# Half-width unit matmuls, packed contexts and a VectorE tail in an eight-core transformer kernel

## The diff under test

1. Units Q, K, V, bo and Wo: every matmul that wrote 128 partitions is issued as two that write 64 each.
2. The normalised context goes to a staging tile `cs`, and small DMA copies (`sp_pack`) put its groups of 24 rows together, so that the contexts fill six chunks of 128 partitions. `Wo`, `AoT` and the projection `OP` shrink from eight chunks to six.
3. The residual preparation (`dve_hs`) of tiles 8 to 15 is moved: four after tile 7, four after tile 11.
4. The pieces of fc2_U are requested only when their block's transposes have landed.
5. The last block's residual is added by VectorE, and the last tile is multiplied, added and stored in two halves.

```diff
-    CN = [at("CN%d" % b, NP * TB, BF16, (40, 48, 56, 160)[b]) for b in range(NB)]
+    CN = [at("CN%d" % b, 6 * TB, BF16, (40, 48, 56, 160)[b]) for b in range(NB)]
+    cs = [at("cs%d" % b, TB, BF16, (46, 54, 62, 166)[b]) for b in range(NB)]
...
-    Wo = at("Wo", NP * D, BF16, 0)
+    Wo = at("Wo", 6 * D, BF16, 0)
...
-    AoT = at("AoT", 6 * 1024, BF16, 72)
+    AoT = at("AoT", 6 * 768, BF16, 72)
...
-    fill([(STEPS * 7, STEPS * 7 + 13, ("W", hc, h)) for hc in range(NP) for h in range(2)],
-         STEPS * 7, STEPS * 7 + 13, lambda g: 2.1)
+    fill([(STEPS * 7, STEPS * 7 + 13, ("W", hc, h)) for hc in range(6) for h in range(2)],
+         STEPS * 7, STEPS * 7 + 13, lambda g: 1.6)
...
-                m = pe.matmul(bank[:, :], w[:, 128 * c:128 * (c + 1)],
-                              x1T[j][:, TB * c:TB * (c + 1)], start=c == 0, stop=c == CH - 1)
+                for o in (0, 64):
+                    m = pe.matmul(bank[o:o + 64, :], w[:, 128 * c + o:128 * c + o + 64],
+                                  x1T[j][:, TB * c:TB * (c + 1)], start=c == 0, stop=c == CH - 1)
...
-                m = pe.matmul(bank[:, 0:384],
-                              x1T[t // 4][:, TB * c + 128 * (t % 4):TB * c + 128 * (t % 4 + 1)],
-                              vU[:, w0 + 384 * c:w0 + 384 * (c + 1)], start=c == 0, stop=c == CH - 1)
+                for o in (0, 64):
+                    x0 = TB * c + 128 * (t % 4) + o
+                    m = pe.matmul(bank[o:o + 64, 0:384], x1T[t // 4][:, x0:x0 + 64],
+                                  vU[:, w0 + 384 * c:w0 + 384 * (c + 1)], start=c == 0, stop=c == CH - 1)
...
-                m = pe.matmul(bank[:, :], AoT[:, 1024 * jc + 128 * p:1024 * jc + 128 * (p + 1)],
-                              oVp[jc][:, TB * h:TB * (h + 1)], start=jc == 0, stop=jc == 5)
+                for o in (0, 64):
+                    a0 = 768 * jc + 128 * p + o
+                    m = pe.matmul(bank[o:o + 64, :], AoT[:, a0:a0 + 64],
+                                  oVp[jc][:, TB * h:TB * (h + 1)], start=jc == 0, stop=jc == 5)
...
-        dve.tensor_tensor(CN[j][:, TB * p:TB * (p + 1)], CT[k % 2][:, :], rb[k % 2][:, :],
+        if p:
+            dve.wait_ge(d_pk[j], 16 * packs(p))
+        dve.tensor_tensor(cs[j][:, :], CT[k % 2][:, :], rb[k % 2][:, :],
                           ALU.mult)._wait_ge(c_rb, k + 1).then_inc(c_n, 1)
...
+    def pieces(p):
+        out = []
+        for q in range(4):
+            r0 = 96 * p + HQ * q
+            n = min(HQ, 128 - r0 % 128)
+            out.append((q, 0, r0, n))
+            if n < HQ:
+                out.append((q, n, r0 + n, HQ - n))
+        return out
...
+    def sp_pack(sp, k):
+        p, j = k // 4, k % 4
+        sp.wait_ge(c_n, k + 1)
+        for q, i, r, n in pieces(p):
+            sp.dma_start(CN[j][r % 128:r % 128 + n, TB * (r // 128):TB * (r // 128 + 1)],
+                         cs[j][32 * q + i:32 * q + i + n, :]).then_inc(d_pk[j], 16)
...
             if t % 4 == 0:
-                pe.wait_ge(c_n, 29 + b)
+                pe.wait_ge(d_pk[b], 16 * packs(NP))
...
-            for p in range(NP):
+            for i in range(6):
                 for h in range(2):
                     m = pe.matmul(bank[:, TB * h:TB * (h + 1)],
-                                  CN[b][:, TB * p + 128 * (t % 4):TB * p + 128 * (t % 4 + 1)],
-                                  Wo[:, D * p + TB * h:D * p + TB * (h + 1)],
-                                  start=p == 0, stop=p == NP - 1)
+                                  CN[b][:, TB * i + 128 * (t % 4):TB * i + 128 * (t % 4 + 1)],
+                                  Wo[:, D * i + TB * h:D * i + TB * (h + 1)],
+                                  start=i == 0, stop=i == 5)
...
-            if t >= 2 and t + 6 < NT:
-                dve_hs(dve, t + 6)
             if t in (7, 11, 15):
                 dve_op_rs(dve, t)
+            if t in (7, 11):
+                for i in range(1, 5):
+                    dve_hs(dve, t + i)
...
     def pool_f2u(pool, q):
         pool.wait_ge(o_pe, 4 * q + 4)
+        for i in range(4):
+            pool.wait_ge(d_tu[i], 16 * (q + 1))
...
+    def pe_v_last(pe):
+        pe.wait_ge(F3.kv, 14)
+        for h in range(2):
+            for c in range(CH):
+                m = pe.matmul(DB[3][:, TB * h:TB * (h + 1)],
+                              f3.KA[:, TB * c + 384:TB * c + 512],
+                              f3.wv(c)[:, TB * h:TB * (h + 1)], start=c == 0, stop=c == CH - 1)
+            m.then_inc(e_v, 1)
+
+    def dve_last(dve):
+        for n in range(12, 15):
+            tt = f3.tt[n % 2]
...
+            dve.scalar_tensor_tensor(tt[:, :], DB[2 * (n % 4) % 4 + 1][:, :], 0.5, f3.rt[n % 2][:, :],
+                                     ALU.mult, ALU.mult)._wait_ge(F3.v, n + 1).then_inc(F3.kv, 1)
+            dve.tensor_tensor(S[n][:, :], S[n][:, :], tt[:, :],
+                              ALU.add)._wait_ge(F3.kv, n + 1).then_inc(e_add, 1)
...
+        for h in range(2):
+            sl = slice(TB * h, TB * (h + 1))
+            dve.scalar_tensor_tensor(f3.tt[1][:, sl], DB[3][:, sl], 0.5, f3.rt[1][:, sl], ALU.mult,
+                                     ALU.mult)._wait_ge(e_v, h + 1).then_inc(e_kv, 1)
+            dve.tensor_tensor(S[15][:, sl], S[15][:, sl], f3.tt[1][:, sl],
+                              ALU.add)._wait_ge(e_kv, h + 1).then_inc(e_add, 1)
```

More of the change, by code:

```diff
@@ L329, in build_program @@
     d_oU, d_oV = sem("d_oU"), sem("d_oV")
+    d_pk = [sem("d_pk%d" % b) for b in range(NB)]
     d_s = [sem("d_s%d" % t) for t in range(NT)]
@@ L942, in pe_unit @@
             for jc in range(6):
-                m = pe.matmul(bank[:, :], oB[:, 128 * jc:128 * (jc + 1)],
-                              oVp[jc][:, TB * u[1]:TB * (u[1] + 1)], start=jc == 0, stop=jc == 5)
+                for o in (0, 64):
+                    m = pe.matmul(bank[o:o + 64, :], oB[:, 128 * jc + o:128 * jc + o + 64],
+                                  oVp[jc][:, TB * u[1]:TB * (u[1] + 1)], start=jc == 0, stop=jc == 5)
         else:
@@ L984, in dve_unit @@
         elif kind == "A":
-            m = dve.tensor_copy(AoT[:, 1024 * u[1] + TB * u[2]:1024 * u[1] + TB * (u[2] + 1)],
-                                bank[:, :])
+            dst = AoT[:, 768 * u[1] + 384 * u[2]:768 * u[1] + 384 * (u[2] + 1)]
+            m = dve.tensor_copy(dst.rearrange("p (g e) -> p g e", e=HQ),
+                                bank[:, :].rearrange("p (g e) -> p g e", e=32)[:, :, 0:HQ])
         elif kind == "ob":
@@ L1084, in dve_norm, with packs, sp_phase1 @@
             dve.wait_ge(d_sp[3], 16)
-        dve.tensor_tensor(CN[j][:, TB * p:TB * (p + 1)], CT[k % 2][:, :], rb[k % 2][:, :],
+        if p:
+            dve.wait_ge(d_pk[j], 16 * packs(p))
+        dve.tensor_tensor(cs[j][:, :], CT[k % 2][:, :], rb[k % 2][:, :],
                           ALU.mult)._wait_ge(c_rb, k + 1).then_inc(c_n, 1)
     last_step = [step_of(k // 4, k % 4, 2 * (k % 4) + 1) for k in range(32)]
+    def pieces(p):
[7 more added lines that the diff above has]
+        return out
+    def packs(p):
+        return sum(len(pieces(i)) for i in range(p))
+    def sp_pack(sp, k):
[4 more added lines that the diff above has]
+                         cs[j][32 * q + i:32 * q + i + n, :]).then_inc(d_pk[j], 16)
+    def sp_phase1(sp):
+        for k in range(32):
+            sp_pack(sp, k)
     INV, NORM = 1, 2
@@ L1592, in pool_phase2 @@
         pool.dma_start(wv3[:, :], dram["wvT"]).then_inc(d_wv3, 16)
+    e_v, e_kv, e_add = sem("e_v"), sem("e_kv"), sem("e_add")
+    def pe_v_last(pe):
[9 more added lines that the diff above has]
+            tt = f3.tt[n % 2]
+            if n < 14:
+                dve.wait_ge(F3.add, n - 1)
+            else:
+                dve.wait_ge(e_add, 1)
+            dve.wait_ge(F3.sig, n + 1)
+            dve.scalar_tensor_tensor(tt[:, :], DB[2 * (n % 4) % 4 + 1][:, :], 0.5, f3.rt[n % 2][:, :],
+                                     ALU.mult, ALU.mult)._wait_ge(F3.v, n + 1).then_inc(F3.kv, 1)
+            dve.tensor_tensor(S[n][:, :], S[n][:, :], tt[:, :],
+                              ALU.add)._wait_ge(F3.kv, n + 1).then_inc(e_add, 1)
+        dve.wait_ge(F3.sig, 16)
+        dve.wait_ge(e_add, 2)
+        for h in range(2):
[4 more added lines that the diff above has]
+                              ALU.add)._wait_ge(e_kv, h + 1).then_inc(e_add, 1)
     def pe_phase3(pe):
@@ L1605, in pe_phase3 @@
                 pe.wait_ge(d_wv3, 16)
-            for t in range(4):
+            for t in range(3 if b == NB - 1 else 4):
                 pe_v(pe, F3, f3, b, t)
+        pe_v_last(pe)
     def act_phase3(act):
@@ L1635, in dve_phase3 @@
                 dve_rs(dve, F3, mvD, sdD, rsD, nmD, 12, 16)
-            for t in range(4):
-                dve_kv(dve, F3, f3, b, t)
+            if b < NB - 1:
+                for t in range(4):
+                    dve_kv(dve, F3, f3, b, t)
+        dve_last(dve)
     def pool_phase3(pool):
```

(18 more changed lines are left out.)

## What the kernel has to compute

```python
def ffn(x):                       # W_r, W_k, W_v: 1024 x 1024
    x_prev = shift_by_one_token(x)
    r = sigmoid((mu_r * x + (1 - mu_r) * x_prev) @ W_r.T)
    k = (mu_k * x + (1 - mu_k) * x_prev) @ W_k.T
    return r * (square(relu(k)) @ W_v.T)

def attn(hidden):                 # 16 heads of 64, rank 48 for q, k and v
    x = layernorm(hidden)
    Q, K, V = (x @ q_U @ q_V + q_b), (x @ k_U @ k_V + k_b), (x @ v_U @ v_V + v_b)
    ctx = causal_softmax(Q @ K.T / 8) @ V
    h = hidden + ctx @ out_U @ out_V + out_b          # out rank 768
    x2 = layernorm(h)
    return h + gelu(x2 @ fc1_U @ fc1_V + fc1_b) @ fc2_U @ fc2_V + fc2_b

x = x + 0.5 * ffn(layernorm(x))
x = x + attn(layernorm(x))
x = x + 0.5 * ffn(layernorm(x))
```

## Baseline

| | |
|---|---|
| time, median of 3 runs | 1105.22 us (1103.16 to 1220.65) |
| the profiled execution: its own time | 1107.47 us |
| its span (slowest core) | 1105.9 us |
| the other cores' spans | 1096.6 to 1103.4 us |
| TensorE busy | 1045.6 us (95%), 5514 matmuls |
| VectorE busy | 549.0 us (50%) |
| ScalarE busy | 537.2 us (49%) |
| GpSimd busy | 196.9 us (18%) |
| TensorE's share of the chain that ended last | 73% |

### One profiled run, no edit

How to read it: one execution, slowest core, us unless ns; L and a number is a source line. 1 busy time by engine, 2 the same in 40 slices (tenths; PEclk the granted TensorE clock), 3 DMA queues, 4 the chain that set the end, 5 groups by cost and what they waited for, 6 DMA issues and landing times.

```text
span 1105.9 us, 15186 instructions; the slowest of 8 cores (1096.6 to 1105.9 us)
## 1 busy us (share of the span) xinstructions
PE 1045.6 (95%) x5514; PEld 438.7 (40%) x5514; DVE 549.0 (50%) x1011; ACT 537.2 (49%) x646; POOL 196.9 (18%) x189
## 2 busy tenths in 40 slices
PE   3989999999999999989998999999999999999995
PEld 1434444443333333333333444444444444444442
DVE  6468988654554545565557870012030433743611
ACT  2335255357777778866764435333323354333220
POOL 2021431300000002100021217750000000113113
PEclk9999999999999999998998999999999999999998
DMA  8973387712111018530167979940210016032211
GB/s 164 207 204 86 68 160 155 172 21 58 20 20 20 2 20 121 80 48 1 58 138 195 144 85 177 205 86 18 54 24 1 1 39 115 20 95 90 55 46 77
DMA packets 89734, 92.62 MB, mean 84 GB/s; under 512 B 66112, under 2 KB 70336, under 8 KB 88384
## 3 DMA queue, kind: packets, MB, share of 16 engines
q0 software_dynamic: 20112, 52.74, 26.3%
q1 hardware_dynamic: 69552, 38.92, 15.1%
HBM read 91.94 MB, written 16.78 MB: 98 GB/s over the span
## 4 chain that ended last, share of the span: by engine, by line
PE 73%; DVE 12%; DMA 5%; issue 4%; ACT 3%; SPq 1%; POOL 1%; POOLq 0%; DVEq 0%; ACTq 0%
PE ub L900 11%; PE db L1374 10%; PE db L1340 9%; PE sd L1030 6%; PE ct L1065 6%; PE db L378 6%; PE db L1312 5%; PE db L352 5%; PE db L366 4%; DMA wv<-wvT 4%; PE ub L908 3%; DVE st L417 3%; PE db L1353 3%; PE db L1327 2%; PE ub L948 2%
## 5 line engine op out<-in xcount | busy, mean ns | idle before, releaser
L1040 ACT ACTIVATE AT<-sd 128x1024 bf16<-128x1024 f32 (+1 forms) x320 | 267.7, 897 | 99.1 <-PE sd L1030 98.7
L1423 ACT ACTIVATE HM<-db,csts 128x512 bf16<-128x512 f32 x128 | 80.8, 684 | 138.9 <-PE db L1340 138.8
L1374 PE MATMUL db<-HM,f2U 128*128 128x512 bf16 x512 | 120.3, 379 | 1.6 <-ACT HM L1423 1.6
L1340 PE MATMUL db<-P,f1V 128*128 128x512 bf16 x512 | 120.3, 379 | 0.1
L1030 PE MATMUL sd<-Qr,Kr 64*128 64x512 bf16 (+3 forms) x640 | 93.4, 352 | 8.5 <-ACT AT L1040 8.0
L1065 PE MATMUL ct<-AT,VA 128*64 128x512 bf16 (+3 forms) x640 | 90.1, 361 | 3.3 <-DVE AT L1047 3.3
L1374 PEld LDWEIGHTS db<-HM,f2U 128*128 128x128 bf16 x512 | 49.9, 98 | 62.5 <-issue 3.3
L1340 PEld LDWEIGHTS db<-P,f1V 128*128 128x128 bf16 x512 | 50.0, 98 | 60.8 <-issue 0.8
L1515 DVE CAST P<-db 128x1024 bf16<-128x1024 f32 x4 | 4.9, 1225 | 138.3 <-PE db L1374 138.3
L900 PE MATMUL ub<-x1T,Wq 128*128 128x512 bf16 x256 | 68.6, 387 | 1.9 <-DVE tta L406 1.6
L900 PE MATMUL ub<-x1T,kU 128*128 128x512 bf16 x256 | 66.3, 381 | 0.2 <-DVE Wq L961 0.2
(11 more groups left out here) (155 smaller groups left out, 1331.4 us busy)
## 6 DMA issues: line engine op xcount, KB each, us to landing
S<-xs POOLq DMA_DIRECT2D x32, 512.0 KB, 11.7
xs<-X SPq DMA_DIRECT2D x4, 2048.0 KB, 9.3
x_out<-S SPq DMA_DIRECT2D x16, 512.0 KB, 2.7
wr<-wrT POOLq DMA_DIRECT2D x4, 1024.0 KB, 18.1
X<-x_in SPq DMA_DIRECT2D x2, 2048.0 KB, 13.9
f1V<-fc1V POOLq DMA_DIRECT2D x16, 256.0 KB, 4.7
f2U<-fc2U POOLq DMA_DIRECT2D x32, 128.0 KB, 5.7
X<-x_in SPq DMA_DIRECT2D x4, 512.0 KB, 7.9
```

What stands on the lines that cost most here:

```text
L1040: act.activation(c3(AT[q % 4])[:, :, off:TB], c3(SD[q % 2])[:, :, off:TB], AF.Exp, scale=0.125)._wait_ge(a_qk, q + 1).then_inc(a_exp, 1)
L1340: m = pe.matmul(bank[:, TB * e:TB * (e + 1)], f1V[ic // 8][:, 1024 * pc + 128 * (ic % 8):1024 * pc + 128 * (ic % 8 + 1)], P1[b][:, TB * pc ...
L1374: m = pe.matmul(DB[2 + p2 // 2][:, TB * (p2 % 2):TB * (p2 % 2 + 1)], f2U[ic // 8][:, 512 * (ic % 8) + 128 * p2:512 * (ic % 8) + 128 * (p2 ...
L1423: m = act.activation(HM[i % 4][:, TB * e:TB * (e + 1)], DB[job_db[("H", b, i)]][:, TB * e:TB * (e + 1)], AF.Gelu_apprx_tanh, bias=scol("fc ...
```

## Timing with the edit

The edit saved 3.1% of the run time.

The changed kernel takes 1070.70 us in the median (1068.94 to 1071.16); the kernel before, run beside it, takes 1105.2 us. The ratio is 0.9687, 95% interval 0.9664 to 0.971: 3.1% faster, about 35 us. All times and ratios here leave out slow runs, in which the cores of one die show a lower granted clock and the time is up to 15% longer.

What follows compares the result with a forecast made beforehand. TensorE, 95% busy over the span, was taken to bound the kernel almost everywhere the change acts. Terms 14 + 5 + 10 + 2.5 = 31 us off 1105 gave about 1075; it predicted 1076 us, range 1062 to 1094.

Steps and rivals of the forecast that it cites:

- Units in halves: Attention: units as 128x64 pairs remove the shape change to the context matmuls, 154 steps x 0.09 = 14 us; least trusted.
- strongest way to no gain: Attention: 128x64 pairs overlap badly, 850 pairs each costing 0.04 us more than a full matmul; ends at about 1108 us.
- Fewer Wo matmuls: End of attention: the merged weight loses 24 of 96 matmuls, 24 x 0.216 = 5 us.
- Output projection: Projection stage: matmuls drop from 256 to 192, 14 us, less about 4 us of TensorE waiting; net 10 us.
- The gross term: Output projection: 64 fewer matmuls x 0.216 = 14 us, before any wait is taken off.
- The wait of 4 us for the normalised tiles: First MLP projection: TensorE arrives 7 us earlier, normalised tiles 0 to 3 hardly earlier, so it waits about 4 us.
- the prediction's own line on VectorE: Output projection: VectorE takes 4.18 us per token tile, 1.28 of it residual preparation; moving that leaves 2.9 to 3.2 us.
- later fc2_U pieces: After the output projection: the fc2_U pieces, now requested later, have tens of microseconds of slack.
- The moved preparation: Output projection: residual preparation, 1.28 us of VectorE's 4.18 us per token tile, moves behind tile 7.
- The packing copies: Packed contexts: the 168 or so small copies land long before they are read.
- Tail: Last block: GpSimd's final add, 2.34 us, becomes half a multiply and half an add on VectorE; about 2.5 us less.

## Looking back

### Why the prediction came out right, and where its terms were off

The main cause of the gain of 35 us is work taken off TensorE, which is busy 95% of the span and sets its pace: 88 matmuls of 0.216 us and one change of tile shape in each step of attention that has units. The attention stage gets 14.2 us shorter by it and the stage of the output projection 10.6 us. A further 8 us come from an end of the kernel that no longer lies on GpSimd. The forecast was 1076 us, faster; the time is 1070.7 us, ratio 0.9687 (0.9664 to 0.971).

**Units in halves, forecast 14 us, measured 10.** The step was: a change of tile shape costs TensorE 0.1 us, halves share the shape of the context matmuls, so one change goes in each of 154 steps. The mechanism was right: six unit chunks before a context group fill 1.32 us as pairs and 1.40 us whole, and with the units whole again the kernel took 1080.6 us, 9.7 us more by the ratios, its attention stage 378.1 us instead of 367.7. The count was too high: the trace has 142 groups of unit matmuls in front of a context group, so the 10.4 us are 0.07 us for each. By the rows, each gains 0.08 us in front of the context group and 0.02 to 0.03 us behind it, some 15 us in all as an estimate; about 2 of these go again because after the 28 shortest groups of scores the halves start 0.08 us later than whole units (0.35 against 0.27 us), and where the remaining 2 us go is not shown. The loss that was named as the strongest way to no gain, pairs that do not overlap, did not come: twelve 128x64 matmuls run as six pairs in 1.32 us, at the rate of one whole matmul a pair. The page "TensorEngine Tiling (Array Packing)" of the Trainium skill, section Key Properties, says that changing the tiling mode drains TensorE and gives no time; the traces fit it, with a cost of 0.08 us for this change.

**Fewer Wo matmuls, forecast 5 us, measured 4 to 5.** The attention stage goes from 372.7 to 367.7 us with the packing when units are halves, and from 381.9 to 378.1 us when they are whole. TensorE's idle time in the stage stays the same (18.2 us before, 18.3 us after, medians of the cores), so the dropped matmuls did not turn into waits.

**Output projection, forecast net 10 us, measured 10.6, by a sum with faults that cancel.** The gross term, 64 x 0.216 = 14 us, holds. The wait of 4 us for the normalised tiles was too long: TensorE waited 1.3 us before the first MLP projection, and about 1 us before the MLP. The prediction said that tiles 0 to 3 would reach the first MLP projection hardly earlier than before, and TensorE 7 us earlier; counted from the first output projection, the last of their transposes landed 4.6 us earlier (23.6 us against 28.2, medians of the cores) and TensorE was through with the eight tiles 5.6 us earlier. The reason for the first is in the prediction's own line on VectorE, whose preparation is gone from tiles 2 and 3 too, and in the transposes, which take 3.1 us each where they took up to 8.2. The reason for the second was left out: on all cores TensorE now starts the stage partly at the lower clock (granted 0.56 to 0.71 over the first 3.9 us) and loses 1.7 us in the median, where it lost about 0.9 us before, to clock and waits together. So 13.8 - 1.3 - 0.9 - 0.8 gives about the 10.6 us. That net 10 was forecast is partly luck.

Of the later fc2_U pieces the prediction said only that they have slack. That was true and missed the point: asked for at their old time, they fill the DMA engines in front of the transposes that TensorE now waits for. With the requests alone put back to their old time the kernel took 1086.7 us, 16 us more, and TensorE stood up to 17.6 us before the projection. With the residual preparation of tiles 8 to 15 put back between the tiles as well, the projection stage took 76.1 us, against 77.1 before the change: the 64 dropped matmuls had then become a wait. In the kernel before, the same requests lengthened the transposes too (5.4, 6.7 and 3.6 us for tiles 1 to 3 on core 5), but the last landed 0.7 us before TensorE came for it, and TensorE waited at most 0.8 us there on any core. The moved preparation, to which the prediction gave the credit, is worth 2 to 3 us, measured with the requests late. The packing copies, 144 and not 168, held nothing up: TensorE idles 0.1 us before the output projection's matmuls in the median, 0.55 us at most.

**Tail, forecast 2.5 us, measured 8 us.** The step that failed in this term was to count only the arithmetic between the last matmul and the store. Before, the span ended 8.6 us after GpSimd's last addition; after, 2.5 us after VectorE's. A memset of 0.11 us on GpSimd, put after VectorE's last addition with nothing waiting for it, made the new kernel 6.6 us slower, and the span again ended 8.6 us after it. In these 8.6 us the trace has GpSimd's closing DRAIN, which goes on for 8.4 us after the engine's last instruction, where VectorE's goes on for 0.04 us. Whoever lets GpSimd finish last pays for it. In the new kernel GpSimd is done with the third block, and its DRAIN is over 33.7 us before the end, under the last block's matmuls.

**The sum.** 14 + 5 + 10 + 2.5, about 31 us, was forecast, and the stages show 14.2 (halves and Wo) + 10.6 + 8.1 = 33: the first term was 4 us too large, the last 6 us too small. That the time came out within 6 us of the forecast owes something to this.

### What to carry to other kernels

When a stage bound by TensorE is made shorter, look at which transfers are under way at its new end: a transfer with much slack can stand in front of one that has none, and then it takes the gain away. Let the engine that ends the kernel be chosen by how long the program takes to end after its last instruction; here an end on VectorE and a store is 6 us cheaper than one on GpSimd. Where different tile shapes alternate on TensorE, giving neighbours the same shape is worth some 0.07 us for each alternation; here the smaller tiles ran in pairs, and what splitting costs where they do not was not measured.

### What the runs showed of the hardware

- After GpSimd's last instruction the span went on for 8.6 us (a full addition, before), 8.9 us (the same, in the changed kernel with the old tail) and 8.6 us (a memset of 0.11 us). All but the last 0.2 us (0.5 us with the old tail) are the rest of a DRAIN of GpSimd. What GpSimd does in it is not shown.
- A transposing DMA of a 128x1024 bf16 tile lands in 3.1 us when no piece of fc2_U is under way and in 13.7 to 18.4 us beside eight to sixteen requested pieces of 128 KB (core 5); the cost differs by core, TensorE's wait being 6.2 to 17.6 us in one run.
- TensorE's granted clock fell at the start of the output projection, behind a stretch of short waits. In the changed kernel TensorE was busy for 8.4 to 8.6 of the 13.1 us ahead of it, with no wait over 1 us, and all eight cores were granted only 0.56 to 0.71 in the next 3.9 us. Before the change it was busy for 8.6 to 9.0 us of as long a stretch, and four cores kept the full clock while the others were granted 0.50 to 0.75.
- A wait of TensorE can cost twice. With the residual preparation alone put back to its old place, all cores wait about 3.7 us before the first MLP projection. On core 5 and four others the 32 matmuls behind it take 7.07 us; on cores 1, 3 and 7 they take 8.6 to 8.8 us, at a lower granted clock. Stretches of core 1 around the wait (busy time of each engine, then the granted clock, DMA share and GB/s):

```profile
592.00:596.40 4.40, 4.31 (x20) 1.76 (x18) 4.30 (x8) 1.82 (x3) 0.00 (x0) 1.00 0.31 61
596.40:600.00 3.60, 0.00 (x0) 0.03 (x1) 3.50 (x8) 0.89 (x3) 0.00 (x0) 1.00 0.37 73
600.00:603.50 3.50, 3.50 (x11) 1.38 (x12) 3.43 (x6) 0.80 (x1) 3.21 (x7) 0.63 0.56 73
```

  After the stretch without a matmul the clock is granted at 0.63 on average for 3.5 us, that is, partly at the lower of its two levels (1.2 GHz) and then at the full 2.4 GHz. With the early requests core 5 came out of 17.6 us of waiting at 0.50 and took 8.95 us for the same 32 matmuls.
